# A mixer and feed-forward layer on eight cores: loads, banks and products ahead of the blocks are rearranged, and the first four weight slabs are requested one by one

## The chip, the cores and the metric

The kernel runs on all 8 cores of one Trainium2 chip, two cores for each of the four sequences, one for each half of its 2048 tokens. Nothing is exchanged between cores. The metric is the device time of the slowest core, in microseconds. A profile is one execution, recorded on each core; the pages and rows here are of the slowest one, core 2.

## The reference

```python
xn = layernorm(x)                                    # x: 4 x 2048 x 4096
proj = xn @ in_proj_w.T                              # gate 8192 | hBC 8192+1024+1024 | dt 128
gate, hBC, dt = split(proj)
hs, B, C = split(silu(conv4(hBC) + conv_b))          # causal, 4 taps, per channel
dt = softplus(dt + dt_bias);  A = -exp(A_log)
# per chunk of 128 tokens, head h of 128, group g of 8:
A_cs = cumsum(A * dt);  G = C B^T (masked);  X = hs * dt
y = (G * exp(A_cs_i - A_cs_j)) X  +  C state * exp(A_cs)  +  D * hs
state = exp(A_cs_last) * state + (B * exp(A_cs_last - A_cs))^T X
s = (rmsnorm_by_group(y * silu(gate)) * norm_weight) @ out_proj_w.T
q = mean(xn[:, 611:2047]);  routing = softmax(q @ router_W.T + router_b)
f = xn @ W.T + b + 2 * sum_e routing_e * (xn @ A_e^T) @ B_e^T      # the LoRA term
out = x + s * silu(f)
```

## The kernel before, in words

Each core keeps the normalized, transposed activations of its 1024 tokens and of the 128 ahead of them in one SBUF tensor, `xn` (32 blocks of 128 features, 1152 tokens). Every projection is a loop over weight slabs of 128 output features: a slab (128 x 4096, cast to bf16 on the way, 2 MB read and 1 MB written) is loaded by the POOL queue into one of four buffers `wr`, and each of its column ranges is one product of 32 matmuls into one PSUM bank (`product`, L317 to L337, matmuls on L326). `slab` (L339) runs the ranges of one slab, requests the slab that is four further on (`load_slab`, L307) when its last product is done, and hands each bank to an eviction. The bank alternates between 0 and 1 (L319), and a product waits until the eviction of the product two before it is done (`group_free`).

The engines' programs are written out by hand as in-order lists (`Queue`, L34). An operation is put on the list of its engine with the tokens that it waits for, and a wait holds everything behind it on that engine. DMAs are requested by `Port.go` (L78): on the SP list (SyncE, `SY`), on the POOL list (`GP`) for weights and constants, or on ScalarE's for feed-forward gates. A transfer that a queue requests is thus also in order with that queue's waits.

A product yields after each eight matmuls, and the schedule counts these yields as steps: a product is four steps, a slab of three products 12. Work of other kinds is put at step numbers (`put`, L646) and is issued between the products of that step, in this order also on VectorE, ScalarE and SyncE.

The stages are these.

- **Tiles** (L471 to L502). Nine tiles of 128 tokens (`x_win`, 2 MB each) come through three buffers `xt`, requested on SyncE as the buffer is freed by the normalization three tiles before. For each: VectorE statistics (`stats`, L365), ScalarE normalization into `xh` (L379), 32 TensorE transposes (L419) and, from tile 1, the query sums (`q_sum`, L388, 32 small matmuls on L391), then four evictions into `xn`. From tile 3 one product a tile of the first three slabs is done in between (`first_piece`): slab 0 (dt) at tiles 3 and 6, slab 1 (B of group 0) at tiles 4 and 7, slab 2 (C of group 0) at tiles 5 and 8, and their last thirds behind tile 8. POOL requests 13 small constants behind tile 1, then three slabs at once, and the fourth with no wait.
- **dt and decay** (L525 to L556). Convolutions of B and C of group 0, softplus, cumulative sums, decays; SyncE stores the sums, reloads `eal`, writes zeros over the 4 MB start state `scr_n0` (L554, one DMA of 8192 rows of 512 B), and stores C.
- **B and C** (L586 to L681). For groups 1 to 7 a slab of B and a slab of C: three products each, evicted by ScalarE into `hbc`, convolved by VectorE (`conv`, L506: four passes, then ScalarE's Silu into `hsT`). Beside them: transposes of B (`b_tokens`, L614), the products of B and C (`g_products`, L624), tables of decays (`tables`), and the other half's eight token tiles (`x_oth`), which are loaded (`other_load`), reduced (`other_stats`), normalized (`other_norm`) and summed for the router's query (`other_sum`).
- **The seam** (L682 to L714). The last G products, the router (softmax over 8 experts, written out and read back as a column `rc_sb`), then a wait of VectorE, ScalarE, TensorE and SyncE for everything so far, stores included. Behind it each engine reads a flag and branches over a long stretch of code that only runs where the first half's state doesn't fade out within 128 tokens (`where_flagged`, L830).
- **The blocks** (L874 to L1064). 64 blocks of 128 channels with two slabs each, 20 steps a block, the scan beside them.
- **The feed-forward** (`ffn`, L1069). It requests its B table `bfl` on POOL, does the LoRA product (slab `a_s`, two ranges of 512 tokens, VectorE scales each into `t2`, L1076), then 32 slabs with an extra matmul from `bfl` and `t2` (L1083) into the same bank and Silu.
- **The output projection** (L1150 to L1199), from stored, normalized blocks.

The lines that set the order around the change:

```python
304:  group_free = [None, None]
313:  for _ in range(3):
314:      load_slab()
319:  p = groups[0] % 2
492:  if ti == 3:
493:      load_slab()
666:  other_load()
712:  first_part = [V.now(), A.now(), PE.now(), *bc_all, eal_ld, acs_st, z_st, pxt[0].now(), pxt[1].now()]
713:  for q in (V, A, PE, SY):
714:      q.wait(*first_part)
```

Of the kernel before, what the change touches and what calls it, by code (L numbers as in the profile page):

```python
# [84 lines left out]
def build_nc():  # L85
# [42 lines left out]
    scr_rt = scratch("scr_rt", [1, 8], F32)  # L128

# [5 lines left out]
    with st:  # L135
# [100 lines left out]
        gst = [at(f"gst{i}", 512, BF16, Z + 16384 + 1024 * i) for i in range(4)]  # L236
        t2 = at("t2", T, BF16, Z + 20480)
# [42 lines left out]
        pk = port("consts2")  # L280
# [14 lines left out]
        for g in range(8):  # L295
            slabs += [w_in_s[128 + g], w_in_s[136 + g]]
        for b in range(NB):
            slabs += [w_in_s[64 + b], w_in_s[b]]
        slabs.append(a_s)
# [4 lines left out]
        group_free = [None, None]  # L304
        groups = [0]

        def load_slab():  # L307
            i = len(w_ld)
            if i >= len(slabs):
                return  # L310
            w_ld.append(pw[i % 4].go(GP, wr[i % 4][:, :], slabs[i], w_free.get(i - 4)))

        for _ in range(3):
            load_slab()
        done = [0]

        def product(i, c0, n, toks=(), extra=None):  # L317

            p = groups[0] % 2  # L319
            groups[0] += 1  # L320
            pb = bank[p]
            wsb = wr[i % 4]
            PE.wait(w_ld[i], group_free[p], *toks)
            for k in range(32):
                last = k == 31 and extra is None
                f = lambda e, k=k, last=last: e.matmul(  # L326
                    pb[:, 0:n], wsb[:, k * 128:(k + 1) * 128], xn[:, k * W + c0:k * W + c0 + n],
                    start=(k == 0), stop=last, skip_group_check=True)
                if last:
                    tok = PE.op(f)  # L330
                else:
                    PE.mute(f)
                if k % 8 == 7 and k != 31:
                    yield
            if extra is not None:
                tok = extra(pb)
            return p, pb, tok  # L337
# [133 lines left out]
        for ti in range(9):  # L471
# [20 lines left out]
            if ti == 3:  # L492
                load_slab()
# [49 lines left out]
        for j in range(8):  # L543
# [10 lines left out]
        z_st = pz.go(SY, scr_n0.rearrange("n (j c) -> n j c", j=64),  # L554
                     zer[:, :].rearrange("n (o c) -> n o c", o=1).broadcast_to((128, 64, 128)), c_v)
# [31 lines left out]
        pBt, pGt, pCt = port("Bt"), [port("Gt0"), port("Gt1")], port("Ct")  # L587
# [3 lines left out]
        oth = list(range(8))  # L591
        pending, loaded = [], []
# [49 lines left out]

        side = {}
# [39 lines left out]
        bc_all = [bc["b"], bc["g0"], bc["g1"], bc["c"]]  # L683
        for left in sorted(side):
            for fn, args in side.pop(left):
                fn(*args)
        q_pe = PE.now()
# [3 lines left out]
        s = V.op(lambda e: e.tensor_copy(q_sb[:, :], bank[7][:, 0:32]), q_pe)  # L691
        PE.wait(s, c_ld)
        for k in range(32):
            f = lambda e, k=k: e.matmul(bank[7][0:1, 64:72], q_sb[:, k:k + 1], rwt_sb[:, k * 8:(k + 1) * 8],
                                        start=(k == 0), stop=(k == 31), skip_group_check=True)
            tok = PE.op(f) if k == 31 else PE.mute(f)
        s = V.op(lambda e: e.scalar_tensor_tensor(rt_sb[0:1, :], bank[7][0:1, 64:72], 1.0 / QWIN, rb_sb[0:1, :],
                                                  ALU.mult, ALU.add), tok)
        s = V.op(lambda e: e.tensor_reduce(rm_sb[0:1, 0:1], rt_sb[0:1, :], axis=AX.X, op=ALU.max), s)
        s = V.op(lambda e: e.tensor_scalar(rm_sb[0:1, 0:1], rm_sb[0:1, 0:1], -1.0, None, ALU.mult), s)  # L700
        s = A.op(lambda e: e.activation(rt_sb[0:1, :], rt_sb[0:1, :], AF.Exp, bias=rm_sb[0:1, 0:1]), s)
        s = V.op(lambda e: e.reduce_sum(rm_sb[0:1, 1:2], rt_sb[0:1, :], axis=AX.X), s)
        s = V.op(lambda e: e.reciprocal(rm_sb[0:1, 2:3], rm_sb[0:1, 1:2]), s)
        s = V.op(lambda e: e.tensor_scalar(rt_sb[0:1, :], rt_sb[0:1, :], rm_sb[0:1, 2:3], SCALING,
                                           ALU.mult, ALU.mult), s)
        prt = port("rt")
        rt_st = prt.go(SY, scr_rt, rt_sb[0:1, :], s)
        for r in range(8):
            rc_ld = prt.go(SY, rc_sb[16 * r:16 * (r + 1), 0:1], scr_rt[0:1, r:r + 1].broadcast_to((16, 1)), rt_st)


        first_part = [V.now(), A.now(), PE.now(), *bc_all, eal_ld, acs_st, z_st, pxt[0].now(), pxt[1].now()]
        for q in (V, A, PE, SY):
            q.wait(*first_part)  # L714

# [123 lines left out]

        SY.wait(eh_tok, z_st)  # L840
        for q, fq in ((SY, FS), (GP, FG), (PE, FP), (V, FV), (A, FA)):
            where_flagged(q, fq)
        for old in hsT:
# [14 lines left out]
              "xt_free": None, "st_free": [None, None], "y_free": [None, None], "stb": [None, None],  # L858
# [207 lines left out]

        gate_st = {}
        pgst = [port(f"gst{i}") for i in range(4)]

        def ffn():  # L1070
            pbfl = port("bfl")
            bfl_ld = pbfl.go(GP, bfl[:, :], b_flat, *first_part)
            tt = []

            def take_t(ci, pb, tok):
                t = V.op(lambda e: e.tensor_scalar(t2[:, ci * 512:(ci + 1) * 512], pb[:, :], rc_sb[:, 0:1],  # L1076
                                                   None, ALU.mult), tok, rc_ld, tk["gcb_use"][0])
                tt.append(t)
                return t
# [240 lines left out]
```

How the kernel before makes its waits and increments, by code:

```python
    def wait(self, *toks):  # L44
        for tok in toks:
            if tok is None:
                continue
            sem, v = tok
            if v <= 0 or self.passed.get(id(sem), 0) >= v:
                continue
            self.passed[id(sem)] = v
            self.todo.append(lambda e, s=sem, v=v: e.wait_ge(s, v))
# [1 line left out]
    def op(self, fn, *toks):  # L54
        self.wait(*toks)
        self.n += 1
        self.todo.append(lambda e, f=fn, s=self.sem: f(e).then_inc(s, 1))
        return (self.sem, self.n)
# [16 lines left out]
    def go(self, q, out, in_, *toks):  # L75
        q.wait(*toks)
        self.n += 16
        q.todo.append(lambda e, o=out, i=in_, s=self.sem: e.dma_start(out=o, in_=i).then_inc(s, 16))
        return (self.sem, self.n)
```

## Time and profile before

| | |
|---|---|
| median of 3 runs | 3798.04 us (3797.23 to 3803.11) |
| the profiled execution | 3800.32 us |
| its span, slowest core (2) | 3798.7 us |
| spans of the eight cores | 3787.2 to 3798.7 us |
| TensorE busy | 3627.9 us, 96% |
| VectorE, ScalarE busy | 1739.1 us, 1006.5 us |

The span runs from the first to the last instruction of the core. Engines are PE (TensorE matmul), PEld (its weight loads), DVE (VectorE), ACT (ScalarE), POOL, and SP (SyncE); a q behind the name is the queue that issues DMAs. A busy share is an average over stages with different limits, so a stage is read by its own stretch: the tiles last to some 127 us, B and C to 434 us, the blocks from 455 to 2420 us, the feed-forward to about 2900 us, and the output projection to the end.

### The profile page before, as it was taken

The page shows a single profiled execution, that of the slowest core. Times are in us where ns is not written, and L with a number is a line of the kernel's source. Part 1 is how long each engine was busy: PE and PEld are TensorE (multiplying, and loading weights), DVE is VectorE, ACT ScalarE, POOL GpSimd, SP SyncE. Part 2 cuts the span into 40 slices and gives each one's busy share as a digit, 9 for nine tenths or more (in the row PEclk, how much of TensorE's full clock was granted, in tenths as well). Part 3 has the DMA queues.
Part 4 walks back from the last instruction along what each step waited for, and adds up shares of the span by engine and source line. Part 5 has one row for each costly group of instructions (what it writes and reads, how often), then busy time and mean ns, then how long its engine had stood idle before and what let it go on. Part 6 is the DMA issues. An engine that isn't in the chain of part 4 may idle for free.

```text
span 3798.7 us, 56237 instructions; the slowest of 8 cores (3787.2 to 3798.7 us)
## 1 busy us (share of the span) xinstructions
PE 3627.9 (96%) x22075; PEld 1945.6 (51%) x22330; DVE 1739.1 (46%) x3583; ACT 1006.5 (26%) x1214; POOL 152.1 (4%) x228
## 2 busy tenths in 40 slices
PE   4589799999999999999999999999999999999999
PEld 4356455555555555555555555444444444444444
DVE  5245366777777777777777777510000110011111
ACT  4233234434444334344344343310000000000000
POOL 0000000000000000000000000000000000000000
PEclk8789899999999999999999999999999999999999
DMA  9655566677777777777777776677456745455552
GB/s 251 130 127 145 116 128 140 140 157 160 153 161 160 154 155 159 159 158 155 156 163 153 158 156 154 143 149 173 90 97 147 168 111 134 118 127 126 119 134 61
DMA packets 161650, 545.50 MB, mean 144 GB/s; under 512 B 17074, under 2 KB 60098, under 8 KB 124002
## 3 DMA queue, kind: packets, MB, share of 16 engines
q0 software_dynamic: 30832, 255.43, 40.4%
q1 hardware_dynamic: 121330, 277.96, 23.9%
q10 hardware_dynamic: 9216, 8.39, 0.7%
q8 instruction: 181, 2.97, 0.3%
q14 instruction: 91, 0.75, 0.1%
HBM read 726.79 MB, written 69.73 MB: 210 GB/s over the span
## 4 chain that ended last, share of the span: by engine, by line
PE 88%; DVE 3%; ACT 3%; DMA 2%; issue 2%; SPq 1%; DVEq 0%; ACTq 0%
PE bank L326 62%; PE bank L1158 22%; DMA xt<-x_win 1%; SPq L78 1%; DVE bst L369 1%; PE bank L975 1%; DVE cacc L513 1%; ACT xh L379 1%; PE bank L905 1%; DMA nr<-scr_n 1%; PE bank L930 1%; PE bank L981 1%; PE bank L1083 0%; ACT lbc L897 0%; DMA xt<-x_oth 0%
## 5 line engine op out<-in xcount | busy, mean ns | idle before, releaser
L326 PE MATMUL bank<-xn,wr 128*128 128x512 bf16 (+5 forms) x13813 | 2592.9, 344 | 66.0 <-ACT hbc L442 48.2
L326 PEld LDWEIGHTS bank<-xn,wr 128*128 128x128 bf16 x13984 | 1347.5, 98 | 1164.2 <-issue 75.1
L1158 PE MATMUL bank<-nr,wo 128*128 128x512 bf16 x4014 | 884.6, 381 | 15.9 <-issue 8.0
L1158 PEld LDWEIGHTS bank<-nr,wo 128*128 128x128 bf16 x4096 | 401.3, 98 | 499.3 <-issue 18.6
L1171 DVE TENSOR_TENSOR tmpo<-bank,gl 128x512 f32<-128x512 f32 x64 | 44.3, 692 | 1174.3 <-PE bank L1158 1149.6
L513 DVE SCALAR_TENSOR_TENSOR cacc<-hbc,convw_sb,cacc 128x1048 f32<-128x1048 f32 (+5 forms) x240 | 315.7, 1315 | 25.4 <-DVE cacc L513 0.5
L945 DVE SCALAR_TENSOR_TENSOR stt<-stt,eal,bank 128x64 f32<-128x64 f32 x896 | 211.6, 277 | 48.7 <-DVE stt L945 1.9
L892 DVE TENSOR_SCALAR dd<-lbc,nacs 128x128 f32<-128x128 f32 x1024 | 206.0, 282 | 0.0
L78 POOL DMA_DIRECT2D wr<-w_in_s x145 | 109.0, 753 | 2225.9 <-PE bank L326 2208.6
L517 ACT ACT_TABLE_LOAD x72 | 92.4, 1283 | 364.8 <-DVE cacc L513 354.8
L442 ACT ACTIVATE hbc<-bank 128x349 f32<-128x349 f32 (+7 forms) x240 | 107.6, 451 | 287.8 <-PE bank L326 287.8
L951 ACT ACTIVATE stb<-stt 128x512 bf16<-128x512 f32 x128 | 80.6, 630 | 293.2 <-DVE stt L945 293.2
L1089 ACT ACTIVATE gst<-bank,fb_sb 128x512 bf16<-128x512 f32 x64 | 44.0, 687 | 387.6 <-PE bank L1083 374.7
L963 DVE TENSOR_TENSOR csdo<-lbc,gcb 128x2048 bf16<-128x2048 f32 x64 | 146.3, 2286 | 0.0
L910 DVE TENSOR_TENSOR xdec<-bank,decT 128x640 bf16<-128x640 bf16 (+1 forms) x128 | 88.2, 689 | 119.1 <-PE bank L905 119.1
L1012 DVE TENSOR_TENSOR acc<-acc,sq 128x512 f32<-128x512 f32 x112 | 77.5, 692 | 140.7 <-ACT sq L1011 140.7
L881 ACT ACTIVATE gsil<-bank 128x512 bf16<-128x512 f32 x128 | 75.0, 586 | 238.7 <-PE bank L326 238.7
L510 DVE TENSOR_SCALAR cacc<-hbc,convw_sb 128x1048 f32<-128x1048 f32 (+4 forms) x80 | 61.4, 767 | 160.2 <-ACT hbc L442 152.9
L895 ACT ACTIVATE em<-dd 128x1024 bf16<-128x1024 f32 x128 | 128.2, 1048 | 0.7
L897 ACT ACTIVATE lbc<-lbc 128x2048 f32<-128x2048 f32 x64 | 121.1, 1893 | 0.0
L369 DVE BATCH_NORM_STATS2 bst<-xt 128x6 f32<-128x512 f32 x136 | 82.3, 678 | 65.7 <-DMA xt<-x_oth 34.7
L517 ACT ACTIVATE hsT<-cacc,convb_sb 128x1048 bf16<-128x1048 f32 (+4 forms) x80 | 93.8, 1173 | 43.3 <-DVE cacc L513 42.5
(117 smaller groups left out, 1505.7 us busy)
## 6 DMA issues: line engine op xcount, KB each, us to landing
wr<-w_in_s POOLq DMA_DIRECT2D x145, 1024.0 KB, 12.3
lbc<-scr_acs SPq DMA_DIRECT2D x64, 1024.0 KB, 5.8
wo<-w_out_s POOLq DMA_DIRECT2D x32, 2048.0 KB, 15.5
wr<-w_ffn_s POOLq DMA_DIRECT2D x32, 1024.0 KB, 10.3
xt<-x_win SPq DMA_DIRECT2D x9, 2048.0 KB, 18.5
xt<-x_oth SPq DMA_DIRECT2D x8, 2048.0 KB, 12.8
gcb<-scr_G SPq DMA_DIRECT2D x64, 256.0 KB, 3.6
gcb<-scr_C SPq DMA_DIRECT2D x64, 256.0 KB, 4.3
```

What stands on the lines that cost most here:

```text
L78: q.todo.append(lambda e, o=out, i=in_, s=self.sem: e.dma_start(out=o, in_=i).then_inc(s, 16))
L326: f = lambda e, k=k, last=last: e.matmul(pb[:, 0:n], wsb[:, k * 128:(k + 1) * 128], xn[:, k * W + c0:k * W + c0 + n], start=(k == 0), stop ...
L369: s = V.op(lambda e, j=j: e.bn_stats(bst[i][:, j * 6:(j + 1) * 6], xt[xb][:, j * 512:(j + 1) * 512]))
L442: t = A.op(lambda e: e.activation(hb[u][:, 3 + c0 - c00:3 + c0 - c00 + n], pb[:, 0:n], AF.Copy), tok, hb_free[u])
L513: s = V.op(lambda e, k=k: e.scalar_tensor_tensor(cacc[:, 0:n], src[:, sh + k:sh + k + n], w[:, k:k + 1], cacc[:, 0:n], ALU.mult, ALU.add), s)
L517: s = A.op(lambda e: e.activation(dst, cacc[:, 0:n], AF.Silu, bias=convb_sb[:, cf:cf + 1]), s, *free)
L892: t = V.op(lambda e, o=o, c=c, h=h: e.tensor_scalar(dd[h][:, c * 128:(c + 1) * 128], lbc[:, o:o + 128], nacs[:, c * 128 + 2 * b + h:c * 12 ...
L895: tk["e%d" % h] = A.op(lambda e, h=h: e.activation(em[:, h * 1024:(h + 1) * 1024], dd[h][:, :], AF.Exp), t, *tk["y_pe"])
L897: tk["sdo"] = A.op(lambda e: e.activation(lbc[:, :], lbc[:, :], AF.Exp), t)
L945: s2 = V.op(lambda e, o=o, j=j, h=h, col=col, part=part: e.scalar_tensor_tensor(stt[:, o:o + 64], stt[:, o - 128:o - 64], eal[:, col:col + 1],
L963: tk["csdo"] = V.op(lambda e: e.tensor_tensor(csdo[:, :].rearrange("n (h t) -> n h t", h=2), lbc[:, :].rearrange("n (h t) -> n h t", h=2), ...
L1158: f = lambda e, k=k: e.matmul(pb[:, :], wo[o % 3][:, k * 128:(k + 1) * 128], nrm(k, hf * 512, 512), start=(k == 0), stop=(k == 63), skip_g ...
```

## The change

It has these parts.

1. *Slabs.* Slab 0 is requested behind tile 0 (ahead of the constants), slab 1 behind tile 2, slab 2 behind tile 4 and slab 3 behind tile 7; POOL waits for the tile's landing.
2. *The first tile of the other half* is requested on SyncE right after the loop over the nine tiles, behind the normalization of tile 6.
3. *The zero write* is cut into eight DMAs of 512 KB, at steps 30, 42, ... 114 of the stage of B and C.
4. *The query sums* of the other half's tiles come three steps later.
5. *Banks.* From group 2 on the products go round four banks (0, 1, 3, 4).
6. *The LoRA product* (slab `a_s`) moves from the start of the feed-forward to the end of the stage of B and C; ScalarE evicts it as f32 and it is stored to `scr_t`. In the last block SyncE loads it back (`t1`, step 14 of that block) and VectorE scales it into `t2` (step 19).
7. *The router and the last G products* become side work at steps 167 (behind C7's matmuls) and 173 (within the LoRA product).
8. *The barrier.* TensorE waits for VectorE alone; VectorE, ScalarE and SyncE for everything as before.

```diff
+        slabs = [w_in_s[144]]
...
+        slabs.append(a_s)
         for b in range(NB):
             slabs += [w_in_s[64 + b], w_in_s[b]]
-        slabs.append(a_s)
...
+        group_free = {0: None, 1: None}
+        mains = [0, 1]
+        def load_slab(*toks):
...
+            w_ld.append(pw[i % 4].go(GP, wr[i % 4][:, :], slabs[i], w_free.get(i - 4), *toks))
+        load_slab(x_ld[0])
         pk = port("consts2")
...
-        for _ in range(3):
-            load_slab()
+        load_slab(x_ld[2])
...
-            p = groups[0] % 2
+            p = mains[groups[0] % len(mains)]
...
-            if ti == 3:
-                load_slab()
+            if ti in (4, 7):
+                load_slab(x_ld[ti])
+        oth_ld = pxt[0].go(SY, xt[0][:, :], x_oth[0:128, :], xt_free[0])
...
-        z_st = pz.go(SY, scr_n0.rearrange("n (j c) -> n j c", j=64),
-                     zer[:, :].rearrange("n (o c) -> n o c", o=1).broadcast_to((128, 64, 128)), c_v)
...
-        oth = list(range(8))
-        pending, loaded = [], []
+        oth = list(range(1, 8))
+        pending, loaded = [], [(10, 0, oth_ld)]
...
+        def zero_state(j):
+            pz.go(SY, scr_n0[:, j * 1024:(j + 1) * 1024].rearrange("n (j c) -> n j c", j=8),
+                  zer[:, :].rearrange("n (o c) -> n o c", o=1).broadcast_to((128, 8, 128)), c_v)
...
-        other_load()
...
-        put(14, other_sum)
+        put(17, other_sum)
...
-            put(43 + 20 * j, other_sum)
+            put(46 + 20 * j, other_sum)
+        for j in range(8):
+            put(30 + 12 * j, zero_state, j)
+        put(167, router)
+        put(173, g_products, 7)
         for g in range(1, 8):
+            if g == 2:
+                mains += [3, 4]
+                group_free[3], group_free[4] = tb_free
...
-        g_products(7)
+        def take_lora(ci, pb, tok):
+            t = A.op(lambda e: e.activation(hbc[:, ci * 512:(ci + 1) * 512], pb[:, :], AF.Copy), tok, hb_free[0])
+            bc["t%d" % ci] = ptl.go(SY, scr_t[:, ci * 512:(ci + 1) * 512], hbc[:, ci * 512:(ci + 1) * 512], t)
+            return t
+        run(slab(HALVES, take_lora))
+        del mains[2:]
...
-        for q in (V, A, PE, SY):
+        PE.wait(V.now())
+        for q in (V, A, SY):
             q.wait(*first_part)
...
+        def lora_load():
+            tk["t1"] = ptl.go(SY, t1[:, :], scr_t, bc["t1"], tk["gcb_use"][0])
+        def lora_scale():
+            tk["t2"] = V.op(lambda e: e.tensor_scalar(t2[:, :], t1[:, :], rc_sb[:, 0:1], None, ALU.mult),
+                            tk["t1"], rt["rc_ld"])
+        put(63 * SPB + 14, lora_load)
+        put(63 * SPB + 19, lora_scale)
...
             bfl_ld = pbfl.go(GP, bfl[:, :], b_flat, *first_part)
-            tt = []
...
-            yield from slab(HALVES, take_t)
...
-                                                    skip_group_check=True), bfl_ld, *tt)
+                                                    skip_group_check=True), bfl_ld, tk["t2"])
```

The router's own lines are the same as before, moved into a function.

## Rows read from the trace of the kernel before

**Rows 1.** The page's busy times, share of the span, instructions.

```profile
PE 3627.9 (96%) x22075; PEld 1945.6 (51%) x22330; DVE 1739.1 (46%) x3583; ACT 1006.5 (26%) x1214; POOL 152.1 (4%) x228
```

**Rows 2.** Busy times by stretch: the stall, the stage of B and C, the blocks.

```profile
core 2: us, PE busy (x) PEld busy (x) DVE busy (x) ACT busy (x) POOL busy (x), PEclk, DMA share, GB/s
145.00:200.00 55.00, 13.71 (x72) 9.07 (x73) 12.24 (x25) 9.10 (x16) 0.53 (x1) 0.57 0.77 183
...
210.00:435.00 225.00, 203.32 (x1533) 133.00 (x1531) 107.24 (x147) 75.02 (x78) 8.32 (x12) 0.93 0.61 144
...
1000.00:1400.00 400.00, 398.17 (x2707) 227.22 (x2733) 293.40 (x636) 162.56 (x201) 19.62 (x26) 1.00 0.75 158
```

**Rows 3.** TensorE's waits, 0 to 460 us: total, times, longest.

```profile
PE bank L326 <- ACT hbc L442: 48.2, 4, 36.4
...
PE bank L391 <- ACT xh L379: 19.5, 5, 5.4
...
PE bank L631 <- ACT hsT L517: 8.9, 2, 7.2
```

**Rows 4.** Timeline, 127 to 215 us: start, us, instruction, [idle before it <- releaser].

```profile
149.85 4.84 PE L326 MATMUL bank<-xn,wr 128*128 128x368 bf16 x16 [9.75 <-ACT hbc L442]
...
150.99 1.28 DVE L635 TENSOR_TENSOR gstg<-bank,cmask_sb 128x512 bf16<-128x512 f32 x2
...
153.52 21.66 SPq L78 DMA_DIRECT2D scr_C<-hsT  x1
...
187.01 4.84 DVE L369 BATCH_NORM_STATS2 bst<-xt 128x6 f32<-128x512 f32 x8 [34.74 <-DMA xt<-x_oth]
...
194.51 3.63 PE L326 MATMUL bank<-xn,wr 128*128 128x259 bf16 x16 [36.45 <-ACT hbc L442]
```

**Rows 5.** DMA queues, 0 to 130 us: packets, MB, share of the 16 engines.

```profile
q1 hardware_dynamic: 1584, 18.91, 45.3%
q0 software_dynamic: 1024, 4.81, 20.9%
```

**Rows 6.** The slabs' seven loads, 0 to 140 us (tile wr).

```profile
DMA to landing us min/median/max: 10.9/22.2/56.1
```

**Rows 7.** Timeline of the tiles, 0 to 135 us.

```profile
25.30 2.19 POOL L78 DMA_DIRECT2D wr<-w_in_s  x4
...
50.22 4.84 DVE L369 BATCH_NORM_STATS2 bst<-xt 128x6 f32<-128x512 f32 x8 [6.38 <-DMA xt<-x_win]
...
75.89 3.73 PE L326 MATMUL bank<-xn,wr 128*128 128x259 bf16 x32
...
84.58 4.84 DVE L369 BATCH_NORM_STATS2 bst<-xt 128x6 f32<-128x512 f32 x8 [3.80 <-DMA xt<-x_win]
...
91.34 4.83 DVE L369 BATCH_NORM_STATS2 bst<-xt 128x6 f32<-128x512 f32 x8
...
103.79 1.95 PE L419 MATMUL bank<-ident_sb,xh 128*128 128x128 bf16 x32
```

**Rows 8.** Timeline of the stage of B and C: two query sums and what follows.

```profile
248.56 0.99 PE L391 MATMUL bank<-qm_sb,xh 128*128 128x1 bf16 x32 [5.42 <-ACT xh L379]
249.42 2.72 PE L326 MATMUL bank<-xn,wr 128*128 128x384 bf16 x8
...
306.85 11.89 PE L326 MATMUL bank<-xn,wr 128*128 128x259 bf16 x72
```

**Rows 9.** Timeline of the seam, 425 to 475 us.

```profile
444.34 1.75 PE L694 MATMUL bank<-rwt_sb,q_sb 128*1 128x8 f32 x64 [1.28 <-DVE q_sb L691]
...
449.14 0.22 DVE L704 TENSOR_SCALAR rt_sb<-rt_sb,rm_sb 1x8 f32<-1x8 f32 x1
...
454.76 20.42 PE L326 MATMUL bank<-xn,wr 128*128 128x384 bf16 x109 [8.67 <-DVE hbc L845]
```

**Rows 10.** The feed-forward's start: POOL's and VectorE's timeline, and bfl's landing.

```profile
2421.46 0.53 POOL L78 DMA_DIRECT2D bfl<-b_flat  x1 [0.49 <-issue]
...
2427.41 0.75 DVE L1076 TENSOR_SCALAR t<-bank,rc_sb 128x512 bf16<-128x512 f32 x1 [0.64 <-PE bank L326]
...
DMA to landing us min/median/max: 15.4/15.4/15.4
```

More of the change, by code:

```diff
@@ L128, in build_nc @@
     scr_rt = scratch("scr_rt", [1, 8], F32)
+    scr_t = scratch("scr_t", [128, T], F32)
     scr_n0 = scratch("scr_n0", [128, INTER], F32)
@@ L236, in build_nc @@
         gst = [at(f"gst{i}", 512, BF16, Z + 16384 + 1024 * i) for i in range(4)]
+        t1 = at("t1", T, F32, Z + 16384)
         t2 = at("t2", T, BF16, Z + 20480)
@@ L279, in build_nc @@
         x_ld[2] = pxt[2].go(SY, xt[2][:, :], x_win[256:384, :])
+        V.op(lambda e: e.memset(beps[:, :], EPS))
+        V.op(lambda e: e.memset(bone[:, :], 1.0))
+        V.op(lambda e: e.memset(ones_sb[:, :], 1.0))
+        c_v = V.op(lambda e: e.memset(zer[:, :], 0.0))
+        slabs = [w_in_s[144]]
+        for g in range(8):
+            slabs += [w_in_s[128 + g], w_in_s[136 + g]]
+        slabs.append(a_s)
+        for b in range(NB):
+            slabs += [w_in_s[64 + b], w_in_s[b]]
+        slabs += [w_ffn_s[o] for o in range(32)]
+        pw = [port(f"w{i}") for i in range(4)]
+        w_ld = []
+        w_free = {}
+        group_free = {0: None, 1: None}
+        groups = [0]
+        mains = [0, 1]
+        def load_slab(*toks):
+            i = len(w_ld)
+            if i >= len(slabs):
+                return
+            w_ld.append(pw[i % 4].go(GP, wr[i % 4][:, :], slabs[i], w_free.get(i - 4), *toks))
+        load_slab(x_ld[0])
         pk = port("consts2")
@@ L641, in g_products, with router @@
             bc["b_pe"] = tok
+        def router():
+            s = V.op(lambda e: e.tensor_copy(q_sb[:, :], bank[7][:, 0:32]), PE.now())
+            PE.wait(s, c_ld)
+            for k in range(32):
+                f = lambda e, k=k: e.matmul(bank[7][0:1, 64:72], q_sb[:, k:k + 1], rwt_sb[:, k * 8:(k + 1) * 8],
+                                            start=(k == 0), stop=(k == 31), skip_group_check=True)
+                tok = PE.op(f) if k == 31 else PE.mute(f)
+            s = V.op(lambda e: e.scalar_tensor_tensor(rt_sb[0:1, :], bank[7][0:1, 64:72], 1.0 / QWIN, rb_sb[0:1, :],
+                                                      ALU.mult, ALU.add), tok)
+            s = V.op(lambda e: e.tensor_reduce(rm_sb[0:1, 0:1], rt_sb[0:1, :], axis=AX.X, op=ALU.max), s)
+            s = V.op(lambda e: e.tensor_scalar(rm_sb[0:1, 0:1], rm_sb[0:1, 0:1], -1.0, None, ALU.mult), s)
+            s = A.op(lambda e: e.activation(rt_sb[0:1, :], rt_sb[0:1, :], AF.Exp, bias=rm_sb[0:1, 0:1]), s)
+            s = V.op(lambda e: e.reduce_sum(rm_sb[0:1, 1:2], rt_sb[0:1, :], axis=AX.X), s)
+            s = V.op(lambda e: e.reciprocal(rm_sb[0:1, 2:3], rm_sb[0:1, 1:2]), s)
+            s = V.op(lambda e: e.tensor_scalar(rt_sb[0:1, :], rt_sb[0:1, :], rm_sb[0:1, 2:3], SCALING,
+                                               ALU.mult, ALU.mult), s)
+            prt = port("rt")
+            rt_st = prt.go(SY, scr_rt, rt_sb[0:1, :], s)
+            for r in range(8):
+                rt["rc_ld"] = prt.go(SY, rc_sb[16 * r:16 * (r + 1), 0:1],
+                                     scr_rt[0:1, r:r + 1].broadcast_to((16, 1)), rt_st)
+        rt = {}
+        def zero_state(j):
+            pz.go(SY, scr_n0[:, j * 1024:(j + 1) * 1024].rearrange("n (j c) -> n j c", j=8),
+                  zer[:, :].rearrange("n (o c) -> n o c", o=1).broadcast_to((128, 8, 128)), c_v)
         side = {}
@@ L681, in build_nc @@
             bc["c"] = pCt.go(SY, scr_C[g], cf_[:, 0:T], c_tok[0])
-        g_products(7)
[L683 to L687, printed above, removed]
-        flag_tok = fl["tok"]
[L691 to L709, printed above, removed]
@@ L712, in build_nc @@
-        first_part = [V.now(), A.now(), PE.now(), *bc_all, eal_ld, acs_st, z_st, pxt[0].now(), pxt[1].now()]
-        for q in (V, A, PE, SY):
+        def take_lora(ci, pb, tok):
[3 more added lines that the diff above has]
+        run(slab(HALVES, take_lora))
+        assert not side
+        del mains[2:]
@@ L714, in build_nc @@
+        bc_all = [bc["b"], bc["g0"], bc["g1"], bc["c"], bc["t1"]]
+        flag_tok = fl["tok"]
+        first_part = [V.now(), A.now(), PE.now(), *bc_all, eal_ld, acs_st, pz.now(), pxt[0].now(), pxt[1].now()]
+        PE.wait(V.now())
+        for q in (V, A, SY):
             q.wait(*first_part)
@@ L838, in where_flagged @@
             q.todo.append(body)
+        z_st = pz.now()
         SY.wait(eh_tok, z_st)
```

29 lines of the change are left out of this document (2 added, 27 removed).

## The prediction, made before the changed kernel was run

> **What bounds the kernel now.** I read the page's busy times first. TensorE is busy 96% of the span [rows 1], so a change gains only where TensorE stands still or runs at its lower clock. The table by stretches says where that is: in 1000 to 1400 us it works 398.17 of 400 us at granted clock 1.00, in 145 to 200 us only 13.71 of 55 at 0.57 [rows 2]. So the blocks give nothing, and the 460 us ahead of them give all there is. The list of waits up to 460 us then names them for TensorE: 48.2 us on evictions into hbc, one of them 36.4; 19.5 us in five waits on xh ahead of the query sums; 7.2 us on hsT ahead of the last G products [rows 3]; the timeline adds 8.67 us at the blocks' first matmul [rows 9].
>
> **Part A, the first load of the other half.** The timeline shows why 36 us are lost. SyncE's queue holds the zero write; the next request on it (scr_C) takes 21.66 us from 153.52 and the first x_oth load comes only behind that [rows 4]. VectorE, done with the G products at 150.99 + 1.28 = 152.27, waits 34.74 us for that tile and starts its statistics at 187.01; the evictions and TensorE stand behind it [rows 4]. The change requests the tile right after the x_win loop, where nothing stands behind it on SyncE until the decay sums are stored. Landed long before 152.27, it lets the statistics start there: 187.01 - 152.27 = **34.7 us gained**. What is late next is VectorE's own chain, which moves as a whole. The ends: 33 (a slower tile) and 36.4 (the whole TensorE wait). The 9.75 us wait of B1's second third [rows 4] stays: two banks still serve g = 1.
>
> The zero write becomes eight pieces, 21.66 / 8 = 2.7 us of SyncE's queue each, at steps 30, 42, ... 114. Behind them stand stores of B, C and G and x_oth loads. A store's buffer is reused 24 steps later, which covers 2.7 us; a load has 13 steps until its statistics. At 11.89 / 72 = 165 ns per matmul [rows 8] a step of eight is 1.3 us, 13 steps 17 us. Between nothing and 21.7 us, I take 2 us lost, since most pieces come behind a load in the queue, not ahead.
>
> **Part B, the stage of B and C.** The query sums come three steps (3 x 1.3 = 4.0 us) later. Of five waits, 19.5 us, longest 5.4 [rows 3], each loses at most 4.0; two like the longest leave 1.4 each: about 17 gained. Four banks from g = 2 remove the other two hbc waits, 48.2 - 36.4 - 9.75 = 2 us. After the 5.42 us wait eight matmuls took 2.72 us, 340 ns each; 72 after another, shorter wait took 165 ns [rows 8]. That is the lower clock level after the one and the upper after the other, 1.4 us lost each time: for four such, 6. Less the 2 of the pieces: 17 + 2 + 6 - 2 = **23 gained**, between 14 (half of the waits return as waits on VectorE's chain) and 28.
>
> **Part C, the seam to the blocks.** Now TensorE waits 7.2 us for the last convolution, 1.28 for q_sb, 8.67 at the blocks' first matmul [rows 3, 9]: 17.1. Afterwards the LoRA product stands between C7 and the last G products. Its 64 matmuls are work in both kernels and cost nothing by the move, if at the same clock; they cover the last convolution but for some 0.5 us (my estimate: the product's first five eighths against 7.2 us and the router's chain of 5 us, 444.34 to 449.36), though the router's chain now stands ahead of that convolution on VectorE and its Exp table load ahead of the Silu on ScalarE. The router's nine requests on SyncE now stand ahead of C7's store, which nothing awaits until the barrier. The 1.28 stays. Of the 8.67, what follows VectorE's last router operation (449.14 + 0.22) is 5.4 us of branch over the flagged code [rows 9], and I keep it: TensorE's new, shorter wait (for VectorE alone) is over before the LoRA matmuls end, but the branch isn't. 17.1 - 1.3 - 5.4 - 0.5 = **10 gained**. The ends are 6 (all 8.67 stays) and 16 (the branch is hidden). VectorE, ScalarE and SyncE still wait for everything, the new LoRA stores included, then branch; the first block's eviction is due only a third of a slab later, 32 matmuls, 5.3 us, which covers them.
>
> **Part D, the staggered slabs.** Four slabs are requested at 25.3 us and all compete with tiles 3 to 8 [rows 7]. In the first 130 us the tiles' queue takes 45.3% and the software queue 20.9% of the DMA engines [rows 5]: 59 + 27 = 86 us for nine tiles and four slabs, 6.6 us a piece, and they run without a gap. So the engines are the bound of this phase, and staggering only reorders. But tile 7, which starts at 84.58 [rows 7], now has three slabs ahead of it, not four: 6.6 us earlier. Tile 8 shares with slab 3, which is requested as tile 7 lands: 0 to 6.6 earlier than its start at 91.34 [rows 7]. TensorE's transposes of tile 8 (103.79) follow. I take **4 gained**, between 7 and a loss of 3 (half a piece: slab 0 now runs beside tiles 1 and 2, which had the engines to themselves). POOL, waiting for tiles 4 and 7, holds back only slabs that wait for TensorE anyway. Slab 2 is requested as tile 4 lands, 50.2, and first used at 75.9 [rows 7]; slab 3 is used three products behind the last tile.
>
> The Trainium skill (DMA: Bandwidth & Descriptors, Queues, rings and completion order) says that each DMA engine goes round robin between the queues that have work. By that tile 8 gets half of the engines while slab 3 is under way, and this part would be near 3.
>
> **Part E, the feed-forward's B table.** The LoRA product also hid something. Its bfl table is requested as the feed-forward starts, at 2421.46, and takes 15.4 us: it lands at 2436.9 [rows 10]. TensorE's first product there (now LoRA's) ends as VectorE's t<-bank starts, 2427.4 [rows 10]; its first use of bfl is two products behind that. In the new kernel that first product is followed at once by the matmul that reads bfl. 2436.9 - 2427.4 = 9.5 us of wait, and 1.4 of lower clock as above: **11 lost**, between 0 (the table lands early) and 13. Its request still stands behind the slab request that waits for the last block, so I don't see it earlier. The reload of t (512 KB) and its scaling, requested six steps ahead of the feed-forward, lie beside the last block's products and cost nothing; late by more than the table they would add to this wait.
>
> **Sum.** 34.7 + 23 + 10 + 4 - 11 = 61 us. The profiled execution took 3800.3 us (span 3798.7), 2.3 above the median of the runs; I take the gain off the median: 3798.0 - 61 = **3737 us**.
>
> **Rivals.**
> 1. *The removed waits come back in the stage of B and C.* VectorE and ScalarE are in order, with a tile's statistics ahead of a convolution: a TensorE that no longer stops may wait for hsT instead, or an x_oth tile may land late behind a zero piece. For it: the waits sit close to that chain [rows 8]. Against it: VectorE works only half of the time there [rows 2]. Then part B is worth 7: 3753. Chance 0.14.
> 2. *No new wait at bfl.* For it: the transfer shares the engines with one slab only, and it may come quicker; against it: 15.4 us in this trace, in the same place. 3737 - 11 = 3726. Chance 0.12.
> 3. *Staggering doesn't do what it says.* The same 13 pieces pass through the same busy engines, and tile 8 with slab 3 ends when it ended before. Part D is 0: 3741. Chance 0.15. This is the mechanism that the Trainium skill states (the same page, Issuing engines are not separate DMA queues): requests of all engines run on the same 16 DMA engines and interleave; rows 5 agree with it.
> 4. *Slower: slab 2 comes late.* It is requested only at 50.2 and needed at 75.9, and TensorE, in order, holds the transposes of every later tile behind it. The longest landing of a slab here is 56.1 us [rows 6]; with that it is 106.3 - 75.9 = 30 late, 3767. The sign turns where a landing exceeds 75.9 - 50.2 + 61 = 87 us; at twice the longest, 112, it is 87 late: 3824. Against it: those 56.1 us were behind three other slabs. Chance 0.03, and 0.01 for a landing that just cancels the gain.
>
> My forecast has the rest, 0.55. Faster by over 0.2% (7.6 us, about what a measurement of this kernel can tell from no change): forecast and rivals 1 to 3, 0.96; within 0.2%: 0.01; slower: 0.03. **The range:** the ends of the parts are 33 + 14 + 6 - 3 - 13 = 37 and 36.4 + 28 + 16 + 7 - 0 = 87; not all fall one way, and rivals 1 and 2 lie at 45 and 72. I take 41 to 78 us of gain, 3720 to 3757.
>
> **What the new profile would show.** A: no wait of VectorE on x_oth near 150 us, and eight requests of the zero write of some 2.7 us. B: waits on xh under 4 us in sum, granted clock near 1.00 from 200 to 400 us. C: the LoRA matmuls ahead of the last G products, and one wait of some 5 us at the blocks' first matmul. D: TensorE's tile-8 transposes near 100 us. E: a wait of 9 to 10 us on bfl at the first L1083-like matmul. I am wrong in the main if TensorE still stands still by 30 us between 140 and 210, or if slab waits appear in the tile phase.

## The result, and the profile after

The changed kernel took **3760.35 us** in the median of four executions (3741.21, 3755.95, 3764.75 and 4023.32), the kernel before beside it 3799.38. In some executions of any of these kernels one die or a pair of cores shows a lower granted clock than the others and takes longer (in the 4023.32 one die, 0.91 against 0.99), so an execution with such a die is left out below, the parts are read in one trace, and kernels are compared by the spans of their cores at the usual clock. The other three executions have a median of 3755.95 us, and the ratio without the fourth is 0.9879 (95% interval 0.9839 to 0.992): 1.2% faster, where 3737 us or 1.6% was forecast. The range ended at 3757: the median of all four is 3.4 us above it, that of the three 1.0 us within. The profiled execution took 3741.21 us against 3800.3, its eight spans 3722.9 to 3739.6, median 3730.65.

The page's busy line, answering [rows 1], and the table by stretches of core 2, answering [rows 2] (same columns):

```profile
PE 3631.0 (97%) x22330; PEld 1941.5 (52%) x22330; DVE 1738.2 (46%) x3582; ACT 1008.8 (27%) x1217; POOL 152.2 (4%) x228
```
```profile
145.00:200.00 55.00, 44.23 (x297) 28.66 (x298) 26.96 (x41) 14.85 (x24) 1.56 (x2) 0.85 0.57 145
200.00:400.00 200.00, 191.25 (x1536) 124.49 (x1535) 105.27 (x147) 77.31 (x79) 8.38 (x13) 0.99 0.72 178
...
1000.00:1400.00 400.00, 399.58 (x2748) 227.41 (x2746) 294.97 (x638) 160.88 (x199) 20.30 (x26) 1.00 0.64 159
```

The stall of 145 to 200 us is filled from 13.71 to 44.23 us of work, and the stage behind it runs at 0.99. TensorE's waits on core 2 up to 420 us (total, times, longest), answering [rows 3]:

```profile
PE bank L422 <- DMA qm_sb<-qmask: 25.2, 1, 25.2
PE bank L329 <- ACT hbc L445: 12.9, 3, 9.7
...
PE bank L567 <- DVE nacs L573: 5.9, 1, 5.9
PE bank L329 <- issue: 4.3, 1, 4.3
PE bank L633 <- ACT hsT L521: 2.7, 4, 1.7
PE bank L620 <- ACT hsT L521: 1.8, 2, 1.3
PE bank L329 <- DMA wr<-w_in_s: 1.4, 1, 1.4
PE bank L394 <- ACT xh L382: 1.3, 3, 0.5
```

Of 48.2 us on hbc 12.9 are left, of 19.5 on xh 1.3. The timeline of core 2, against [rows 4, 7, 9, 10]: the first x_oth request, the last tile's transposes, the first x_oth statistics, a piece of the zero write, the seam, and the feed-forward's start.

```profile
85.44 0.33 SPq L78 DMA_DIRECT2D xt<-x_oth  x1
...
102.81 1.95 PE L422 MATMUL bank<-ident_sb,xh 128*128 128x128 bf16 x32
...
151.20 4.83 DVE L372 BATCH_NORM_STATS2 bst<-xt 128x6 f32<-128x512 f32 x8
...
192.51 0.43 SPq L78 DMA_DIRECT2D scr_n<-zer  x1
...
374.71 10.53 PE L329 MATMUL bank<-xn,wr 128*128 128x512 bf16 x48
...
385.59 0.61 PE L633 MATMUL bank<-hsT,hsT 128*128 128x128 bf16 x8 [0.35 <-ACT hsT L521]
...
386.04 3.62 PE L329 MATMUL bank<-xn,wr 128*128 128x512 bf16 x16
...
393.96 11.98 PE L329 MATMUL bank<-xn,wr 128*128 128x384 bf16 x64 [4.30 <-issue]
...
408.02 20.42 PE L329 MATMUL bank<-xn,wr 128*128 128x384 bf16 x104 [2.09 <-ACT hbc L445]
...
2362.75 0.53 POOL L78 DMA_DIRECT2D bfl<-b_flat  x1 [0.63 <-issue]
...
2376.87 0.59 PE L1105 MATMUL bank<-t,bfl 128*128 128x512 bf16 x1 [8.41 <-DMA bfl<-b_flat]
```

On core 2 the span fell from 3798.7 to 3730.6, 68.1 us. By the starts of the same work: tiles 1.0 (103.79 to 102.81), part A 34.8 (187.01 to 151.20, less that 1.0), part B 26.5 (the end of C7's products 434.87 to 372.58, less the 35.8), part C 10.5 (the seam's 19.9 us become 21.4 with 14.15 of LoRA in it, and 2.1 are given back at 408.02). That makes 72.8, but the output's first matmul comes only 62.5 earlier (2901.47 to 2838.99), so 10.35 are lost between; I put them to part E, though whatever else differs in the blocks is in them. Another 5.6 are gained in the output itself, which no part of the change aimed at. The ends of C7's products and the output's starts, before and after in turn:

```profile
430.79 4.08 PE L326 MATMUL bank<-xn,wr 128*128 128x384 bf16 x24
```
```profile
371.12 1.46 PE L329 MATMUL bank<-xn,wr 128*128 128x384 bf16 x8
```
```profile
2901.47 28.89 PE L1158 MATMUL bank<-nr,wo 128*128 128x512 bf16 x122 [7.98 <-issue]
```
```profile
2838.99 26.26 PE L1180 MATMUL bank<-nr,wo 128*128 128x512 bf16 x109 [7.98 <-issue]
```

Slowest core against slowest core it is 59.1, for on core 4, the slowest after, an x_oth tile lands late and G products wait behind it:

```profile
281.02 4.85 DVE L372 BATCH_NORM_STATS2 bst<-xt 128x6 f32<-128x512 f32 x8 [7.11 <-DMA xt<-x_oth]
...
293.98 1.01 PE L633 MATMUL bank<-hsT,hsT 128*128 128x128 bf16 x8 [6.09 <-ACT hsT L521]
```

### The profile page after: what moved, and what is told of

Its sections match the earlier page's. It is cut to its first block, busy times and chain, and to the rows that moved or that the text cites. A ratio compares the mean times of both kernels' runs of the same rounds, so it can differ in the third digit from the quotient of the medians.

```text
span 3739.6 us, 56500 instructions; the slowest of 8 cores (3722.9 to 3739.6 us)
## 1 busy us (share of the span) xinstructions
PE 3631.0 (97%) x22330; PEld 1941.5 (52%) x22330; DVE 1738.2 (46%) x3582; ACT 1008.8 (27%) x1217; POOL 152.2 (4%) x228
## 4 chain that ended last, share of the span: by engine, by line
PE 90%; DMA 4%; DVE 3%; ACT 2%; issue 1%; DVEq 0%; SPq 0%; ACTq 0%; POOLq 0%; POOL 0%
PE bank L329 62%; PE bank L1180 24%; DMA xt<-x_oth 1%; PE bank L996 1%; DVE bst L372 1%; DMA xt<-x_win 1%; DVE cacc L517 1%; PE bank L951 1%; PE bank L1002 1%; PE bank L926 1%; DMA qm_sb<-qmask 1%; PE bank L1105 0%; DMA bfl<-b_flat 0%; ACT lbc L918 0%; ACT xh L382 0%
## 5 line engine op out<-in xcount | busy, mean ns | idle before, releaser
L1057 DVE SCALAR_TENSOR_TENSOR nb<-nb,nw_sb,rstd 128x1024 bf16<-128x1024 bf16 x64 | 81.8, 1279 | 47.5 <-DMA nb<-scr_y 30.9
```

## The experiments

Medians of a run's eight core spans in its profiled execution are the comparison (of the cores at the usual clock, where some are not): 3730.65 for the changed kernel. "The stage" is the stretch from the first x_oth statistics to the router's matmuls, median of the cores: 221.7 us in the changed kernel.

**The changed kernel again**, no edit.

> The changed kernel once more, five rounds. My theory: an execution that nothing disturbs takes 3737 to 3745 us, as the profiled one (3741.2), and the two at 3756 and 3765 were lengthened from outside, with lower granted clocks on some cores; so the median here is near 3741, 57 us below before. The rival: the kernel itself has become unsteady, and the median lies near 3756 again, with executions spread over 20 us.

One of its eight executions can be compared: 3736.86 us, its cores 3720.5 to 3735.3, as in the profiled execution of the result. The median that theory and rival speak of was not obtained.

**Part D undone: slabs at once.**

```diff
-        load_slab(x_ld[0])
-        load_slab(x_ld[2])
+        for _ in range(3):
+            load_slab()
...
-            if ti in (4, 7):
-                load_slab(x_ld[ti])
+            if ti == 3:
+                load_slab()
```

> Only the staggering is undone: constants behind tile 1, then three slabs at once, and the fourth with no wait. My theory after the trace: the 16 DMA engines bound the tile phase either way, so staggering moves TensorE's transposes of tile 8 by 1 to 3 us only (102.8 us on core 2 against 103.8 before); this kernel is 0 to 4 us slower than the changed one. First rival (the prediction's part D): it is 4 to 7 us slower. Second rival: it is faster, by 1 to 3 us, since the first slab no longer runs beside tiles 1 and 2 and the first transposes no longer wait for the query mask until 25.2 us.

Measured 3739.57 us, ratio 0.9844 (0.9829 to 0.986), core spans' median 3729.25. The last tile's transposes start at 103.93 us (median of cores), against 102.75 in the changed kernel and 99.75 to 102.25 in the later runs with the same staggered slabs: staggering brings them forward by 1 to 4 us. Of that nothing is seen in the spans, where it would have to show beside differences of 3 us between runs of like kernels.

**Part E's table early.**

```diff
         def ffn():
-            bfl_ld = pbfl.go(GP, bfl[:, :], b_flat, *first_part)
...
+            if b == 1:
+                bfl_ld = pbfl.go(GP, bfl[:, :], b_flat, *first_part)
```

> The feed-forward's B table is requested behind block 1 in place of at the feed-forward's start; nothing else differs. My theory (part E): TensorE's wait of 8.4 us at its first bfl matmul and the 1.5 to 2 us of lower clock behind it go, 10 us: near 3731 where the changed kernel takes 3741. The rival: the reload and scaling of t, hidden behind that wait so far, is next, and less than half of it is gained: above 3736.

Measured 3733.73 us, ratio 0.9832 (0.9808 to 0.9857), core spans' median 3721.05: 9.6 us less than the changed kernel. The timeline of its core 2 has the matmul without a wait, and eight behind it in 1.89 us, where the changed kernel took 3.26 behind its wait:

```profile
2368.86 0.38 PE L1103 MATMUL bank<-t,bfl 128*128 128x512 bf16 x1
2369.07 1.89 PE L329 MATMUL bank<-xn,wr 128*128 128x512 bf16 x8
```

**Part A undone: load late, zero write whole.**

```diff
-        oth_ld = pxt[0].go(SY, xt[0][:, :], x_oth[0:128, :], xt_free[0])
+        z_all = pz.go(SY, scr_n0..., zer..., c_v)
...
+        other_load()
-        for j in range(8):
-            put(30 + 12 * j, zero_state, j)
```

> The first load of the other half goes back behind the decay sums, and the zero write in front of it is one DMA again; all else as in the changed kernel. My theory (part A): VectorE waits 34 to 36 us for that tile again, and the time is 33 to 38 us above the changed kernel's, near 3776. The rival: part of the gain came from other parts' slack in the stage of B and C, and this kernel is only 15 to 25 us above it.

Measured 3766.03 us, ratio 0.9915 (0.9897 to 0.9933), core spans 3753.7 to 3763.4, median 3758.7: part A is worth 28 us at the end, between the two theories. VectorE waits again (core 2), and SyncE shows why:

```profile
146.39 21.39 SPq L78 DMA_DIRECT2D scr_C<-hsT  x1
167.83 0.43 SPq L78 DMA_DIRECT2D xt<-x_oth  x1
```
```profile
179.61 4.84 DVE L372 BATCH_NORM_STATS2 bst<-xt 128x6 f32<-128x512 f32 x8 [32.85 <-DMA xt<-x_oth]
```

Of the 34.8, 3 us are given back in the stage, which takes 218.6 us here against 221.7: behind the first tile VectorE waits for x_oth 0 to 2.2 us here on seven cores and 4.9 on the eighth, 1.3 to 11.5 in the changed kernel. Another 2.8 are the tiles, whose last transposes start earlier in this run (100.0), within the spread of the runs with the same tiles.

**Load early, zero write whole**, and its counterpart, **load late, zero write split.**

```diff
+        z_all = pz.go(SY, scr_n0..., zer..., c_v)
-        for j in range(8):
-            put(30 + 12 * j, zero_state, j)
```
```diff
-        oth_ld = pxt[0].go(SY, xt[0][:, :], x_oth[0:128, :], xt_free[0])
+        other_load()
```

> The zero write is one request again, at its old place on SyncE; the first x_oth load stays right behind the x_win loop. Theory (what counted was the queue order: the load stood behind the zero write, however the write is cut): the first x_oth statistics stay near 151 us, and the time stays within 6 us of the changed kernel measured beside it in the first runs, 3732 to 3747. The second x_oth load and the store of C0 now stand behind a request that holds SyncE some 22 us, so the statistics of the second tile may wait up to 10 us, which would show as a wait of VectorE and cost up to 5. Rival (cutting the write in eight is what gained): VectorE waits for x_oth near 150 us as before, and the time is 3760 or more.

> The first x_oth load stands behind the decay sums and the first store of C again, but the zero write is cut in eight and comes later, as in the changed kernel. Theory (SyncE's order: with the long request gone from ahead of it, the load is asked for near 150 us and lands some 5 to 12 us later): VectorE waits 3 to 12 us for the first x_oth tile instead of 35, and the time lies 2 to 10 us above the changed kernel. Rival (the early place of the load is what counts): VectorE waits over 20 us for it.

The first: 3740.89 us, ratio 0.9844 (0.9794 to 0.9894), core spans' median 3727.2, statistics at 147.56 on core 2 without a wait. The requests behind the zero write are held as ever, but no engine waits for them:

```profile
147.56 4.84 DVE L372 BATCH_NORM_STATS2 bst<-xt 128x6 f32<-128x512 f32 x8
```
```profile
146.51 0.61 SPq L78 DMA_DIRECT2D scr_n<-zer  x1
147.17 12.96 SPq L78 DMA_DIRECT2D scr_C<-hsT  x1
160.23 8.52 SPq L78 DMA_DIRECT2D scr_B<-btst  x1
```

The second (one execution to compare, 3748.49 us): core spans' median 3742.55, 12 above. The load is asked for at 151.64 and the statistics start 16 us later, in core 2:

```profile
151.64 0.42 SPq L78 DMA_DIRECT2D xt<-x_oth  x1
```
```profile
167.73 4.85 DVE L372 BATCH_NORM_STATS2 bst<-xt 128x6 f32<-128x512 f32 x8 [16.75 <-DMA xt<-x_oth]
```

So the 32.85 us have two parts, 21 of held queue and 11.8 of transfer (167.83 to 179.61); with the queue free the transfer alone is left, 16 us here. By the spans the first part is worth 16 us (3758.7 to 3742.55) and the second 12. The early place of the load takes away both; having the write in pieces behind the load takes away the first alone, and is not needed once the load is early. (The pieces are also later than the whole write was; the cut alone, at the old place, was not run.) Over the eight cores that wait is 9.9 to 19.5 us: two cores lie within the theory's 12 us, none reaches the rival's 20.

**The query sums back by three steps**, and **two accumulators throughout**: the two halves of part B, each alone.

```diff
-        put(17, other_sum)
+        put(14, other_sum)
...
-            put(46 + 20 * j, other_sum)
+            put(43 + 20 * j, other_sum)
```
```diff
-                mains += [3, 4]
```

> The query sums stand at steps 14 and 43 + 20 j again, three steps earlier. Theory (part B of the prediction: the three steps are what ended the waits on xh): the five waits ahead of the query sums come back, 10 to 20 us in sum, with 1 to 1.5 us of lower clock behind each longer one, and the time grows by 12 to 25 us, to 3750 to 3765. Rival (the waits on xh had gone because the first tile comes earlier, not because of the steps): under 4 us of such waits in sum, and the time within 6 us of the changed kernel.

> The two further accumulators from g = 2 on are taken out; products use two banks throughout. Theory (the banks are a small term of part B, 2 us of waits and a part of the clock's gain): TensorE's waits on evictions into hbc between 110 and 420 us grow by 1 to 4 us, and the stretch from the first x_oth statistics to the router grows by 1 to 5 us against 220 to 224. Rival (the banks carry part B): waits on hbc grow by over 10 us and the stretch by over 10; or the other way, no wait and no microsecond differs, and the banks could be left out.

Sums back: core spans' median 3751.6 (its one execution to compare 3757.87), the stage 245.8 us. Two accumulators: 3757.45 (3764.8), the stage 250.0. The stage alone by stretches, core 2 (us, TensorE's busy time, granted clock, DMA share, GB/s), in the kernel before (to the end of C7's products, since its router comes later; some 30 matmul records are missing there), the changed kernel, with the sums back, and with two accumulators:

```profile
187.00:434.90 247.90, 215.76 (x1626) 0.91 0.55 132
```
```profile
151.20:373.00 221.80, 210.83 (x1659) 0.98 0.71 176
```
```profile
147.50:394.40 246.90, 221.07 (x1661) 0.92 0.63 158
```
```profile
148.20:395.40 247.20, 216.87 (x1659) 0.95 0.65 158
```

**Either half alone leaves the stage as long as before.** The gain needs both. The wait only changes its name (core 2, 110 to 420 us, with the sums back, then with two accumulators):

```profile
PE bank L394 <- ACT xh L382: 20.0, 6, 5.4
```
```profile
PE bank L329 <- ACT hbc L445: 35.4, 9, 9.7
```

ScalarE's timeline with two accumulators shows the mechanism, beside TensorE's line that waits for it:

```profile
205.16 1.20 ACT L521 ACTIVATE hsT<-cacc,convb_sb 128x1088 bf16<-128x1088 f32 x1
206.26 3.79 ACT L382 ACTIVATE xh<-xt,sd 128x4096 bf16<-128x4096 f32 x1
209.96 0.74 ACT L445 ACTIVATE hbc<-bank 128x259 f32<-128x259 f32 x2
```
```profile
210.46 2.72 PE L329 MATMUL bank<-xn,wr 128*128 128x384 bf16 x8 [5.69 <-ACT hbc L445]
```

ScalarE works in order: Silu, the tile's xh (3.79 us), then two evictions. With the sum early, TensorE stops for xh itself at the same time in that run:

```profile
210.21 0.99 PE L394 MATMUL bank<-qm_sb,xh 128*128 128x1 bf16 x32 [5.42 <-ACT xh L382]
```

With the sum late and two accumulators, it fills both and stops for the evictions that stand behind the same xh. Only with the sum late and four accumulators is it past both.

**TensorE waits for everything at the seam.**

```diff
-        PE.wait(V.now())
-        for q in (V, A, SY):
+        for q in (V, A, PE, SY):
```

> TensorE waits at the seam for everything ahead of the blocks again, the stores of the LoRA product among it. Theory (5.4 us of part C is branch and stays either way; what the shorter wait saves is only the landing of the last store): the wait at the blocks' first matmul grows from 4.3 us to 6 to 9 us, the later 2.1 us wait on hbc goes or stays, and the time grows by 0 to 5 us, which these rounds can hardly tell. Rival (the shorter wait hides the branch as well): the wait grows to 10 us or more and the time by over 6 us.

The rival came true in size: the wait at the blocks' first matmul is 16.07 us on core 2 instead of 4.30, and the six cores at the usual clock have a median of 3740.7, 10 above (executed 3762.59 and 3765.69). But it isn't the branch that the shorter wait hides:

```profile
388.72 0.32 SPq L78 DMA_DIRECT2D scr_t<-hbc  x1
398.87 0.32 SPq L78 DMA_DIRECT2D gcb<-scr_G  x1
```
```profile
404.02 28.21 PE L329 MATMUL bank<-xn,wr 128*128 128x384 bf16 x141 [16.07 <-issue]
```

LoRA's last store is asked for at 388.72 (its stores took up to 9.2 us to land in this trace); SyncE passes the barrier at 398.87, and TensorE starts 5.15 us later. The store's landing is what costs, some 10 us, and the branch's 4 to 5 stay in both. Having put a store ahead of the barrier, the change needed the shorter wait.

**The LoRA product back in the feed-forward**, barrier as changed.

```diff
-        put(173, g_products, 7)
-        run(slab(HALVES, take_lora))
+        g_products(7)
...
+            yield from slab(HALVES, take_t)
```

> The LoRA product stands at the start of the feed-forward again and the last G products follow C7 directly; the barrier keeps the changed form, in which TensorE waits for VectorE alone. Theory (the move gave part C and took part E, and the two cancel): the wait on hsT ahead of the last G products comes back with 6 to 7.5 us, the wait on the bfl table goes, and the time stays within 5 us of the changed kernel's undisturbed runs, 3735 to 3742. Rival (the seam's other wait, which the LoRA product is thought not to cover, grows too, since no product lies over the barrier): the block's first matmul comes over 12 us later relative to C7's end than in the changed kernel, LoRA's 14 us left out of both, and the time is 3745 or more.

Its four cores at the usual clock took 3724.8 to 3729.6: nothing lost (executed time 3746.34 at the lowest, ratio 0.9826, 0.9798 to 0.9855). On core 2 the seam, LoRA left out, is 20.1 us from the end of C7's products to the blocks, against 7.2, with a hsT wait of 10.81, longer than the theory's 7.5, since the router's chain now stands ahead of that convolution:

```profile
382.72 1.01 PE L633 MATMUL bank<-hsT,hsT 128*128 128x128 bf16 x8 [10.81 <-ACT hsT L521]
389.77 33.65 PE L329 MATMUL bank<-xn,wr 128*128 128x384 bf16 x168 [6.05 <-issue]
```

That is the rival's 12 us; but the later 2.09 on hbc and the 10.35 at the bfl table are gone, so the sum is the theory's: the move of LoRA by itself gains nothing (a median of 3729.35 on those four cores against 3730.65), and pays only once the table is early too (3721.05).

**Tiles asked for earlier**, on top of the early table.

```diff
-            put(22 + 20 * j, other_load)
+            put(18 if j == 0 else 8 + 20 * j, other_load)
```

> On top of the run with the bfl table requested behind block 1: the x_oth loads are put at steps 18, 28, 48, 68 and so on, instead of 22, 42, 62 and so on, so that each stands ahead of the stores of G on SyncE's queue. Theory (the 3 us given back between the first x_oth statistics and the router are tiles that land late, requested behind stores that wait for G): no wait of VectorE on x_oth in any core, waits on hsT ahead of G products under 1.5 us in sum, the stretch from the first x_oth statistics to the router 217 to 219 us on all cores instead of 220 to 232, and the time 3 to 8 us below the run it stands on, 3718 to 3731. Rival (those waits on hsT come from VectorE's and ScalarE's order of work, not from the tiles): the stretch stays at 220 to 223 and the time within 2 us of that run.

VectorE waits for x_oth on none of the eight cores (on all eight of the changed kernel, 1.3 to 11.5 us), and at the usual clock the stage takes 218.1 to 219.4 us. These six cores took 3711.7 to 3719.2, the early table's eight 3712.9 to 3724.4. Executed: 3739.84 us, ratio 0.9828 (0.9771 to 0.9884). The theory holds: the time given back was tiles asked for too late. Within the stage the waits on hsT sum to at most 1.0 us on every core, under the 1.5 of the theory, where the changed kernel had 1.1 to 11.1.

**The decay exponentials behind B1's first eviction**, on top of that.

```diff
-        for j in range(8):
-            s = A.op(... dec ... acs_tok)
+        def decays():
...
+        put(4, decays)
```

> On top of the run with the early tiles: ScalarE's decay exponentials, which stand ahead of the first eviction of B1 on its queue and wait there for VectorE's scan, are issued behind that eviction. Theory (the 9.7 us wait of B1's second third, which the prediction put down to two banks, is ScalarE's order of work: the eviction waits behind exponentials that wait for the scan): that wait falls to under 5 us; VectorE's chain behind it stays, so of some 5 us gained there 0 to 5 are left at the router, and the time is 0 to 6 us below the run it stands on, whose undisturbed cores took 3711 to 3719. Rival (two banks are the bound there): the wait of 9 to 10 us stays, on the next eviction, and the time within 1 us.

```profile
138.69 2.65 PE L329 MATMUL bank<-xn,wr 128*128 128x368 bf16 x16 [1.18 <-ACT hbc L445]
...
156.48 3.63 PE L329 MATMUL bank<-xn,wr 128*128 128x259 bf16 x16 [11.77 <-ACT hbc L445]
```

Beside the first, the same wait in the run that it stands on:

```profile
146.19 4.03 PE L329 MATMUL bank<-xn,wr 128*128 128x368 bf16 x16 [9.74 <-ACT hbc L445]
```

The wait of B1's second third fell from 9.74 to 1.18 (core 1): what held that eviction was ScalarE's order. But the next eviction stands behind the tile's statistics and now has 11.77, where it had 2.43. That is what the rival said: with two banks the wait stays, on the next eviction. Whether four banks would cover it at B1 too, no run shows. The stage gains about 1 us (216.8 to 218.3 at the usual clock), the cores at that clock took 3712.8 to 3719.6: no gain at the end. Executed 3722.41 at the lowest, the lowest time of all runs. Since this edit gains nothing, the early table with the early tiles is the version to keep: by the medians of all eight spans it is 12.5 us below the changed kernel (3718.1 against 3730.65).

## Why the prediction was right, and where it was wrong

**The sign was right and so, in part by luck, the sum.** The median came 23 us above the forecast (19 without the 4023.32). On one core's trace the forecast's 61 us stand against 68, from slowest to slowest 59. That 59 is so near to 61 is luck: 5.6 us at the output that nobody foresaw, against some 9 lost on core 4. The rest of the difference to the median is the clock of pairs of cores, for which no row of before stood.

**Part A** was right in place and size (34.7 foreseen, 34.8 at the statistics), by the mechanism named. Two things around it were mis-sized. The pieces of the zero write take SyncE 0.37 to 1.54 us each on core 2 (median 0.47), not 2.7, and the requests behind them 0.3 to 0.6, but for one of the two stores of G behind the seventh piece, which took 5.1. Cut and spread over 103 us, the write's hold isn't shared out evenly: most of it is gone, and what is left falls on one store. And the 2 us given back came not from pieces but from x_oth tiles that land late: with the same pieces and earlier tiles the stage takes 218.1 to 219.4 us instead of 221.7. The Trainium skill (DMA: Bandwidth & Descriptors, Issuing engines are not separate DMA queues) says that the time a sequencer takes to start a DMA is usually small beside the DMA. That agrees with the pieces' median of 0.47; behind the whole write the request of a 256 KB store took 21.39, longer than the 11.8 in which the 2 MB tile behind it landed, and there the measurement decides.

**Part B** was right in its sum (23 against 26.5) and wrong in its split. The step that failed is "Of five waits, 19.5 us [...] about 17 gained" by the steps and "= 2 us" by the banks. It took each wait of [rows 3] as a term of its own, by the instruction that shows it. Both are one wait behind ScalarE's xh: either half alone gains nothing, the pair some 25 us of the stage. That the sum came out is luck, since the change happened to hold both halves. The clock's 6 us were of the right size: TensorE is busy 6.0 us longer for the same matmuls with two accumulators and 10.2 with the sums back. Their working was not sound, though: the 165 ns of [rows 8] are the mean of 40 matmuls of 384 columns and 32 of 259. Like against like, eight of 384 columns took 2.72 us after the 5.42 us wait and 1.46 in the changed kernel (371.12), so 1.3 us a time.

**The 9.75 us at B1** stayed, as foreseen. The reason given, two banks, is half of it: what holds the evictions is ScalarE's order, the exponentials and behind them the statistics, and two banks let TensorE feel it.

**Part C** came to 10.5 against 10, with 4.30 of branch against 5.4. "The first block's eviction is due only a third of a slab later [...] which covers them" failed by 2.09 us on core 2 (0.5 to 4.4 over the cores): what waits for everything passes the barrier with the store's landing, on SyncE at 401.11, 10.7 us after the request at 390.42.

**Part D** brought 1.0 us at the last tile in this trace and 1 to 4 over the runs, where 4 was foreseen, and nothing at the end, which is rival 3's result. Tiles 7 and 8 came 2.5 and 1.9 us earlier (82.08 and 89.40 against [rows 7]); but slab 2 came 1.41 us late, and slab 0, now beside the first tiles, held up the query mask: TensorE's first transposes start at 25.21 us against 23.71. Whether the staggering is worth 0 or 3 us stays open.

**Part E** came as written: 8.41 us of wait and the slower matmuls behind it, 10.35 by the starts and 9.6 when undone, against 11; rival 2 is out. **Rival 1** came in one of its two forms, tiles late, on core 4 with some 10 us. **Rival 4** did not come: slab 2's lateness was 1.41 us, not 30.

**Not foreseen:** the output's 5.6 us on core 2. Before, TensorE waited 3.7 us there for nr<-scr_n, which the changed trace doesn't have; four other cores (0, 4, 5, 6) waited 1.3 to 2.9 there before, three not at all. No run was made on it, and its cause stays open.

## What to carry to other kernels

When two waits of an in-order engine end at the same instruction of another engine, price them together: taking one away shows the other, and only an experiment with each half alone tells which is needed. Before a load is moved, read what its queue holds ahead of it and how long its transfer takes under load: on core 2 they were 21 and 12 to 16 us, and moving it takes away both. Work that is moved may have been hiding something where it stood; ask for that transfer earlier in the same change.

## What the runs showed of the hardware

A request on SyncE behind a write of 8192 runs of 512 B was held 20.7 to 22.9 us on the eight cores of one run, and on one core of another 12.96 and 8.52 for the two behind it; on core 2 the requests behind eight writes of 1024 runs took 0.3 to 0.6 us, and one took 5.1. The hold falls on whatever comes next, not on the write (0.61 us). A store of 256 KB, asked for at 388.72, let a barrier go only at 398.87, 10 us later.
